# Moving the layer norm's square root behind the transposes' evictions in ScalarE's queue

### What is the reference?

```python
xn = _layernorm(x, axis=-1)                       # (x - mean) / sqrt(var + 1e-5)
s = attention(xn, Wq, Wk, Wv, Wo)                 # 32 query heads, 8 key/value heads, RoPE, causal
g = silu(mixture(xn, A, B, Wr, br))               # 8 low-rank experts, softmax router
x = x + s * g
```

### What was edited?

`stage_stats` is split in two. The first half keeps the statistics on VectorE and stays where it was, between the affine and the transposes of the current block. The second half (square root on ScalarE, reciprocal and product on VectorE) is emitted after the transposes and evictions of the current block. The first two blocks keep their order.

```diff
-    def stage_stats(tb, dq):
+    def stage_stats_bn(tb, dq):
         pp = tb % 3
         sb0, agg, std, rstd, nmr = SSET[pp]
...
         v3 = p.op("vector", lambda e, a=agg, b0=sb0, n=4 * nbc * 6:
                   e.bn_aggr(sml[:, a:a + 2], sml[:, b0:b0 + n]),
                   waits=[(S_V, vbs)], inc=S_V)
+        return v3
+
+    def stage_stats_chain(tb, v3):
+        pp = tb % 3
+        _sb0, agg, std, rstd, nmr = SSET[pp]
         s1 = p.op("scalar", lambda e, a=agg, s=std:
                   e.activation(sml[:, s:s + 1], sml[:, a + 1:a + 2],
                                AF.Sqrt, bias=sml[:, 53:54], scale=1.0),
...
     for tb in range(TBL):
         sqs = stage_affine(tb, v5s[tb])
-        if tb + 2 < TBL:
-            v5s[tb + 2] = stage_stats(tb + 2, dq[tb + 2])
+        v3n = stage_stats_bn(tb + 2, dq[tb + 2]) if tb + 2 < TBL else None
         stage_transpose(tb, sqs)
+        if v3n is not None:
+            v5s[tb + 2] = stage_stats_chain(tb + 2, v3n)
         if tb + 3 < TBL:
             dq[tb + 3] = stage_dma(tb + 3)
```

More of the change, by code:

```diff
@@ L358, in emit_phase0 @@
         dq[k] = stage_dma(k)
-    v5s = {0: stage_stats(0, dq[0])}
+    v5s = {0: stage_stats_chain(0, stage_stats_bn(0, dq[0]))}
     if TBL > 1:
-        v5s[1] = stage_stats(1, dq[1])
+        v5s[1] = stage_stats_chain(1, stage_stats_bn(1, dq[1]))
     for tb in range(TBL):
         sqs = stage_affine(tb, v5s[tb])
-        if tb + 2 < TBL:
-            v5s[tb + 2] = stage_stats(tb + 2, dq[tb + 2])
+        v3n = stage_stats_bn(tb + 2, dq[tb + 2]) if tb + 2 < TBL else None
         stage_transpose(tb, sqs)
+        if v3n is not None:
+            v5s[tb + 2] = stage_stats_chain(tb + 2, v3n)
         if tb + 3 < TBL:
```

### What does the profiler show before the change?

The page is one execution under the profiler, slowest core; times in us unless marked ns, Lnnn a source line. Parts: engine busy times, 40 slices in busy tenths (PEclk is TensorE's granted clock), DMA queues, the critical chain, the costliest instruction groups (busy, mean ns, idle before and its releaser), DMA issues. The chain is left out here.

```text
span 4068.0 us, 50729 instructions; the slowest of 8 cores (4039.1 to 4068.0 us)
## 1 busy us (share of the span) xinstructions
PE 3429.5 (84%) x17444; PEld 1681.0 (41%) x17444; DVE 1019.6 (25%) x2164; ACT 1091.4 (27%) x2035; POOL 525.8 (13%) x677
## 2 busy tenths in 40 slices
PE   2565888889888888898888888879883999999998
PEld 1432444444444444444444444444441444444443
DVE  4522222132222222222222222222221212121211
ACT  2530134143235233414323423341441000000000
POOL 1210011010001000101100100110110212121212
PEclk8677998999998898898989889989996999999999
DMA  5421111110201110201020111020126444444442
GB/s 172 152 74 43 53 30 52 43 50 29 68 27 50 50 45 29 70 24 50 29 68 27 50 50 45 29 71 24 53 67 224 133 157 135 155 137 153 138 152 83
DMA packets 368660, 313.90 MB, mean 77 GB/s; under 512 B 10008, under 2 KB 337952, under 8 KB 359456
## 3 DMA queue, kind: packets, MB, share of 16 engines
q1 hardware_dynamic: 354592, 260.33, 22.5%
q10 hardware_dynamic: 13824, 50.34, 3.1%
HBM read 260.31 MB, written 50.33 MB: 76 GB/s over the span
## 5 line engine op out<-in xcount | busy, mean ns | idle before, releaser
L504 PE MATMUL ps_main<-big,wb 128*128 128x512 bf16 x6144 | 1377.5, 388 | 29.7 <-ACT qk_raw L519 18.7
L504 PEld LDWEIGHTS ps_main<-big,wb 128*128 128x128 bf16 x6144 | 607.7, 99 | 785.2 <-issue 93.1
L738 ACT ACTIVATE pT<-ps_main,sml 128x1024 bf16<-128x1024 f32 (+1 forms) x640 | 671.3, 1074 | 275.2 <-PE ps_main L715 215.0
L749 POOL TENSOR_TENSOR pT<-pT,cm_b 128x128 bf16<-128x128 bf16 x512 | 261.5, 534 | 2545.6 <-ACT pT L738 2544.6
L774 PE MATMUL ps_ctx<-vT_b,pT 128*128 128x129 bf16 x4352 | 458.9, 250 | 117.8 <-POOL pT L749 54.7
L715 PE MATMUL ps_main<-q_b,k_b 128*128 128x512 bf16 x1280 | 458.0, 445 | 56.3 <-ACT qk_raw L519 29.9
L774 PEld LDWEIGHTS ps_ctx<-vT_b,pT 128*128 128x128 bf16 x4352 | 356.2, 113 | 358.3 <-issue 297.4
L928 PE MATMUL ps_W<-big,wb 128*128 128x512 bf16 x2048 | 445.7, 380 | 0.0
L928 PE MATMUL ps_B<-big,wb 128*128 128x512 bf16 x2048 | 444.6, 379 | 0.0
L519 ACT CAST qk_raw<-ps_main 128x512 bf16<-128x512 f32 x160 | 85.1, 591 | 1210.6 <-PE ps_main L504 1210.6
L956 POOL TENSOR_TENSOR outb<-outb,xTb 128x512 f32<-128x512 f32 x128 | 210.9, 1677 | 786.8 <-DVE outb L943 786.8
(11 more groups left out here) (106 smaller groups left out, 1279.4 us busy)
## 6 DMA issues: line engine op xcount, KB each, us to landing
stB<-wqT SPq DMA_DIRECT2D x64, 1024.0 KB, 6.4
stB<-woT SPq DMA_DIRECT2D x34, 1024.0 KB, 7.5
xTb<-xT SPq DMA_DIRECT2D x32, 1024.0 KB, 11.4
outT<-outb ACTq DMA_DIRECT2D x32, 1024.0 KB, 10.6
stA<-woT SPq DMA_DIRECT2D x30, 1024.0 KB, 10.2
stB<-wkT SPq DMA_DIRECT2D x16, 1024.0 KB, 5.6
stB<-wvT SPq DMA_DIRECT2D x16, 1024.0 KB, 6.0
ctxs<-ctst ACTq DMA_DIRECT2D x64, 256.0 KB, 3.3
```

The lines of the kernel that those rows point to most:

```text
L504: e.matmul(psm[:, tc * 512:(tc + 1) * 512], wb[:, c * 128:(c + 1) * 128], big[:, c * T + tc * 512:c * T + tc * 512 + 512], start=st, stop=sp),
L738: e.activation(pT[:, sc * 1024 + t0:sc * 1024 + nn * 512], psm[:, hf * 1024 + t0:hf * 1024 + nn * 512], AF.Exp, bias=ns.sml[:, 54:55], sca ...
L749: e.tensor_tensor(pT[:, o:o + 128], pT[:, o:o + 128], ns.cm_b[:], ALU.mult),
```

### How long did it take before?

| | us |
|---|---|
| time, median of 2 timed executions | 4321.28 |
| the two executions | 4151.62 and 4490.93 |
| time of the profiled execution | 4069.84 |
| span of its slowest core (core 2) | 4068.0 |
| spans of its eight cores | 4039.1 to 4068.0 |
| TensorE busy in the span | 3429.5 (84%) |
| ScalarE busy | 1091.4 (27%) |
| VectorE busy | 1019.6 (25%) |
| GpSimd busy | 525.8 (13%) |

### What was predicted before the run?

The prediction took evictions plus a serial tail, and the load, as floors of a first-stage block; it chose 10.8 us instead of 13.4 us, 34 us over some 13 blocks: 4321 - 34 = 4287 us, predicted 4285 us, between 4080 and 4390 us.

### Did it help?

Faster: a run takes 1.4% less time than it did.

| | before | changed |
|---|---|---|
| median of all timed executions, us | 4072.5 (10) | 4019.0 (11) |
| ratio, with 95% interval | 1 | 0.9864 (0.9847 to 0.9881) |
| time of the profiled execution, us | 4069.8 | 4017.8 |
| its slowest core, span in us | 4068.0 | 4016.0 |

The change makes the kernel 1.4% faster, which is within 2%: 0.0136 x 4072 = 55 us. Both executions behind the 4321.28 us of the first table had been disturbed; undisturbed, the kernel before takes 4064 to 4073 us.

The account below looks back on a forecast made before the run.

Parts of the forecast that it names:

- 4321 - 34 = 4287 us: Whole kernel: time before of 4321 us less 34 us saved in the first stage, the rest untouched; 0.8% less.
- the time stays within 2% and falls: Whole kernel: within 2% with a chance of 0.91; faster by over 2% 0.06, slower by over 2% 0.03.
- The term for a block: First stage: a block of 128 tokens falls from 13.4 us to 10.8 us, 2.6 us less, over some 13 blocks.
- for the load 7.5 to 10 us: First stage: floor from loading a block's 2.1 MB at the 210 to 280 GB/s seen between gaps.
- the way to a slower kernel: First stage: eight loading cores sustain only 150 GB/s, blocks stay at 13.4 us, tail adds 27 us: 4348 us.
- The eviction part of 7.1 us: First stage, ScalarE: a block's 32 transpose evictions at 0.22 us each cost 7.1 us.
- its upper bound: First stage: a block takes 10.3 us if evictions run no faster than the transposes, instead of 9.2 us.
- The tail: First stage: after evictions, square root, reciprocal, product and affine's first quarter take 1.6 us, plus about 0.5 us to first eviction.

### Why was the prediction right about the mechanism and wrong in its numbers?

The main cause: in the old order ScalarE's queue held a square root, whose input hung on the load of the block two further on, ahead of the current block's 32 evictions, of which eight, as many as there are PSUM slots, were ready. ScalarE stood 87 us in that wait between 70 and 240 us, 6.7 us in each block. The new order lets the load run during the evictions: the block fell from 13.4 to 9.8 us, and the stage ended 50.6 us earlier on the mean of the cores, of a measured gain of about 55 us (ratio 0.9864, 0.9847 to 0.9881). That the wait was for the load, and not for the statistics' own time on VectorE, is shown by the old order with the loads of blocks 3 to 15 left out: a block then took 7.7 us, and the wait was 0.9 us.

The waits were linked in a ring: a buffer is free when its transposes are done, then its load starts, then its statistics, then the square root, and only then the evictions that let the next transposes run. The Trainium skill says in "PSUM — Partial Sum Buffer", section "Engine vs sequencer instructions", that the queues of ScalarE, VectorE and GpSimd are strict FIFO. By that rule a ready eviction can't pass a waiting square root, and the trace agrees: at 157.80 us ScalarE had been idle for 7.23 us, and 0.2 us after the square root began it began to evict transposes, eight of which had been finished since 152.1 us.

Point by point:

- The forecast was 4285 us, between 4080 and 4390 us, and the measured median 4019 us lies below that range. The step that failed is the base of "4321 - 34 = 4287 us". The two executions behind 4321 us lay 339 us apart, and the profiled one had taken 4069.84 us, with all cores within 1% of each other; the median of ten turned out at 4072.5 us. The profiled execution should have been the base: 4070 - 34 = 4036 us.
- That the time stays within 2% and falls was right, and 34 of the measured 55 us were forecast: ratio 0.992, measured 0.9864.
- The term for a block was mis-sized. From 7.1 us of evictions and 2.1 us of tail the prediction worked out 9.2 us, or 10.3 us if the evictions run no faster than the transposes, and for the load 7.5 to 10 us; then it took 10.8 us, which none of these reaches. It measured 9.8 us. The load has no part in that: with the loads left out of the changed kernel the block was still 9.9 us. At 9.8 us a block the load ran at 214 GB/s, within the 210 to 280 GB/s that the prediction had read between the gaps. The average of 150 GB/s was the outcome of the ring, not a limit of the load, so the way to a slower kernel, which needed that limit, was not open.
- The eviction part of 7.1 us was too small as well: it measured 7.64 us. In the old order the first pieces of each block were cheap because their transposes had been made during the very wait that the change removes. Without it every eviction follows its transpose, and TensorE starts one each 0.23 us. The prediction had this case as its upper bound.
- The tail was sized right. The prediction added 2.1 us in series for square root, reciprocal, product and affine; the trace after shows 2.23 us. With the square root placed after three quarters of the evictions most of the tail vanished, the block took 8.3 us, and the kernel's ratio was 0.9818 (0.9774 to 0.9862).
- A term was left out. The first eviction also stood behind a square root, at 61 us, with 9.4 us of idle time before it, there for VectorE's own work and not for a load. With the new order in block 0 alone, and the rest as before, the stage ended 6.1 us earlier.
- The sum: the interval between two square roots shrank by 3.6 us instead of 2.6 us, over 13 intervals 46 us instead of 34 us. Outside these intervals lie the evictions of three blocks in either kernel, and they took 2 us more after the change: before, the last three blocks (21.9 us from the last square root to the last eviction); after, the first one (6.6 us) and the last two (17.4 us, with one tail in them). So the evictions' own stretch, from first to last, fell from 195.9 to 151.7 us as the mean of the cores, by 44.2 us; with the first eviction 6.4 us earlier this is the 50.6 us.

### What carries over to other kernels?

In an engine's queue, put the small operation that waits for a load behind the ready work on which the freeing of that load's buffer depends, and look for such a ring whenever a load rate falls to zero in every period. Then count what is put in series instead: here placing it three quarters through the work, when its input had just become ready, took away another 1.5 us of 9.8 us in each block. An average transfer rate with gaps in it says what the waits left of the load, not what the load can do: 150 GB/s here, against 210 to 280 GB/s between the gaps and about 250 GB/s once the gaps were closed. A cost per operation read behind a long wait can be too low, since its input had piled up during the wait (0.22 us for an eviction before, 0.24 us after). And of several times on hand, take the base from an execution whose cores agree.

### What did the runs show of the hardware beyond what was expected?

Eight cores loading at once sustained about 250 GB/s each over whole blocks (2.1 MB in 8.3 us; 242 to 266 GB/s in each stretch of 20 us from 70 to 150 us, on every core), with slices of up to 326 GB/s on core 7. The kernel before averaged 150 GB/s on core 2. DMA of the kernel with the square root after three quarters, core 7, 80 to 180 us (the loads end at about 166 us):

```profile
GB/s 234 213 254 298 249 252 249 257 326 233 202 205 283 326 216 251 231 293 279 247 202 216 269 324 234 267 282 185 287 262 247 295 305 200 7 0 0 3 0 0
```

The Trainium skill, "HBM Reference", section "Specifications (TRN2)", gives about 358 GB/s as the effective share of each core. No run here reached it over a block; 250 GB/s lies below it and does not contradict it.

TensorE's granted clock did not decide the pace of these transposes. From 70 to 190 us its mean was 0.61 to 0.66 of full speed in the kernel before and 0.69 to 0.84 in the changed one, as it alternated between 1.2 GHz (0.50) and 2.4 GHz (1.00). At either level the transposes began 0.23 us apart, as the median of all cores. Two neighbouring stretches of the changed kernel, core 0, with 14 transposes in each (length; busy us of TensorE, its weight loads, VectorE, ScalarE and GpSimd; granted clock; DMA share and GB/s):

```profile
139.40:142.60 3.20, 3.20 (x14) 2.36 (x13) 3.20 (x6) 3.01 (x14) 1.22 (x2) 0.50 0.45 105
142.80:146.20 3.40, 3.04 (x14) 1.67 (x13) 0.86 (x2) 3.38 (x16) 0.00 (x0) 1.00 0.76 230
```

With the loads left out of the kernel before, the granted clock was 1.00 from 70 to 150 us, and the median was 0.23 us there too.
